# One decoder block on one core: another order of work on TensorE and ScalarE from the third score tile on, and the doubly normed rows written by ScalarE

**Profiler page.** How to read it: one execution, slowest core, us unless ns; L and a number is a source line. 1 busy time by engine, 2 the same in 40 slices (tenths; PEclk the granted TensorE clock), 3 DMA queues, 4 the chain that set the end, 5 groups by cost and what they waited for, 6 DMA issues and landing times.

```text
span 86.5 us, 2001 instructions
## 1 busy us (share of the span) xinstructions
PE 76.8 (89%) x728; PEld 65.3 (76%) x728; DVE 52.6 (61%) x165; ACT 48.4 (56%) x119; POOL 21.7 (25%) x60
## 2 busy tenths in 40 slices
PE   3976997999999995799999999999999999999910
PEld 1242464454888894699999899999999999999900
DVE  4799966968256665179781899527040406499840
ACT  0972273980837939669990932909072541288820
POOL 6926209500006074253435050050000000000000
PEclk9998589999999999999999999999999999999999
DMA  0779999943900000000000000000000000027772
GB/s 0 155 174 289 332 365 326 294 94 106 375 4 8 0 8 4 4 0 0 0 0 8 0 0 0 0 0 0 0 8 0 0 0 0 0 71 272 267 282 90
DMA packets 8250, 7.64 MB, mean 88 GB/s; under 512 B 1512, under 2 KB 6320, under 8 KB 8112
## 3 DMA queue, kind: packets, MB, share of 16 engines
q1 hardware_dynamic: 7808, 7.49, 27.5%
q10 hardware_dynamic: 432, 0.01, 0.3%
HBM read 5.40 MB, written 2.11 MB: 87 GB/s over the span
## 4 chain that ended last, share of the span: by engine, by line
PE 78%; ACT 8%; DVE 7%; issue 2%
PE ps L1137 24%; PE ps L1231 9%; PE ps L1118 6%; PE ps L1122 6%; PE ps L1119 6%; PE ps L1021 4%; PE ps L1094 3%; PE ps L1043 3%; PE ps L917 3%; PE ps L1055 3%; ACT hid L564 2%; ACT v_num L537 2%; PE ps L979 1%; PE ps L1083 1%; PE ps L955 1%
## 5 line engine op out<-in xcount | busy, mean ns | idle before, releaser
L1137 PE MATMUL ps<-w_f,hid 128*128 128x128 f32 x192 | 23.0, 275 | 0.0
L1137 PEld LDWEIGHTS ps<-w_f,hid 128*128 128x128 f32 x192 | 22.5, 192 | 0.1
L607 ACT ACTIVATE hid<-ps,ffn_cols 128x384 f32<-128x384 f32 x28 | 15.0, 587 | 13.0 <-PE ps L1122 13.0
L858 DVE SCALAR_TENSOR_TENSOR acc<-ps,gate,acc 128x128 f32<-128x128 f32 x21 | 6.3, 345 | 13.1 <-PE ps L1137 13.1
L442 POOL TENSOR_TENSOR w_lo<-w_f,w_hi 128x512 fp32r<-128x512 f32 x7 | 8.9, 1274 | 14.7 <-ACT w_hi L518 12.3
L1118 PE MATMUL ps<-hn_hi,w_hi 128*128 128x384 f32 x28 | 10.0, 358 | 0.0
L1119 PE MATMUL ps<-hn_hi,w_lo 128*128 128x384 f32 x28 | 9.4, 337 | 0.0
L1122 PE MATMUL ps<-hn_lo,w_hi 128*128 128x384 f32 x28 | 9.4, 337 | 0.0
L917 PE MATMUL ps<-still 128*128 128x512 bf16 x21 | 7.9, 484 | 1.5 <-DVE still L631 1.5
L1231 PE MATMUL ps<-tab,hot 128*128 128x256 f32 x64 | 7.8, 281 | 0.0
L1231 PEld LDWEIGHTS ps<-tab,hot 128*128 128x128 f32 x64 | 7.6, 188 | 0.0
(11 more groups left out here) (183 smaller groups left out, 117.5 us busy)
## 6 DMA issues: line engine op xcount, KB each, us to landing
w_f<-in_w SPq DMA_DIRECT2D x16, 256.0 KB, 5.4
out_y<-w_f SPq DMA_DIRECT2D x6, 256.0 KB, 2.7
cls_all<-cls_dram SPq DMA_DIRECT2D x1, 1024.0 KB, 4.5
out_y<-w_f SPq DMA_DIRECT2D x4, 128.0 KB, 2.4
wm_sb<-in_wm SPq DMA_DIRECT2D x1, 64.0 KB
emb<-in_weight SPq DMA_DIRECT2D x1, 32.0 KB, 2.7
ffn_cols<-in_ffn_columns SPq DMA_DIRECT2D x1, 20.0 KB
ends_i<-in_end_ids ACTq DMA_DIRECT2D x1, 1.0 KB, 2.7
```

The costliest lines, as they stand in the source:

```text
L607: A(hid[:, e % 2, f], ps[:, BK_UP[f], 0:ROWS], ACT.Gelu, bias=b1_col[:, e, f:f + 1]).then_inc(gelu_ready, 1)
L858: V.scalar_tensor_tensor(out=acc[:, i], in0=ps[:, down_bank(e, i), tile_cols(i)], scalar=gate[:, i, e:e + 1], in1=acc[:, i] if e else base ...
L1137: mm = M(ps[:, down_bank(e, i), tile_cols(i)], hid[:, e % 2, f, tile_cols(i)], w2_f[:, e, f], start=(f == 0), stop=(f == FT - 1))
```

**Old kernel.**

| what | value |
|---|---|
| time, median of 3 runs (lowest to highest) | 88.64 us (88.55 to 88.73) |
| the profiled execution: its time, its span | 88.19 us, 86.5 us |
| TensorE matmuls busy | 76.8 us (89% of the span) |
| VectorE / ScalarE / GpSimd busy | 52.6 / 48.4 / 21.7 us |
| chain that ended last | TensorE 78%, ScalarE 8%, VectorE 7%, issue 2% |
| TensorE busy, 17.5 to 25 / 25 to 31 / 31 to 39 / 39 to 82 us | 6.97 of 7.5 / 5.97 of 6 / 6.40 of 8 / 43.00 of 43 us |
| granted clock in those four stretches | 1.00 each |

**Task.**

```python
h = tok(weight, x, end_ids)
# attention on layernorm(h), with a second layernorm inside
A = -(Q[:, :, :, None] - K[:, :, None, :]) ** 2
P = softmax(A / d ** 0.5)
h = h + (P @ V) @ Wm + layernorm(h)
# experts on layernorm(h), again with a layernorm inside
u = layernorm(layernorm(h)) * ln_g + ln_b
logits = u @ w_r.T + b_r
hid = gelu(u @ W1[e] + b1[e]);  out[e] = hid @ W2[e] + b2[e]
h = h + layernorm(h) + sum(gate[e] * out[e] for the two best e)
```

**Modification.** On TensorE the scores of the third tile, the arguments, the turned maxima and the fillers come in another order, with other counts of fillers and two more waits, and `output(1)` stays behind `turn_rows(0)`. The row transposition of tile 2 comes ahead of the first expert's down product of tile 0. VectorE no longer has `double_norm`; ScalarE writes `hn` as scale times the value plus a bias, and GpSimd computes that bias in one more operation for each tile. ScalarE's gelus of the first expert are split in halves, and its copy `high_w1(2)` moves from ahead of the table load to behind `base_rows(1)`.

```diff
--- before.py
+++ after.py
@@ -156,6 +156,7 @@
         var3 = sb("var3", [P, NT, 2])
         rstd3 = sb("rstd3", [P, NT, 2])
         scale3 = sb("scale3", [P, NT])
+        shift2 = sb("shift2", [P, NT])
         shift3 = sb("shift3", [P, NT])
         hn = sb("hn", [P, NT, D])
         hn_t = sb("hn_t", [P, ROWS])
@@ -270,6 +271,7 @@
         logit_done = sem("logit_done")
         logit_ready = sem("logit_ready")
         coef3_ready = sem("coef3_ready")
+        shift2_ready = sem("shift2_ready")
         base_ready = sem("base_ready")
 
         w1hi_ready = sem("w1hi_ready")
@@ -469,6 +471,10 @@
                     pool.wait_ge(var3_ready, 2 * i + 2 - k)
                     G.tensor_tensor(rstd3[:, i, k:k + 1], var3[:, i, k:k + 1], neg_half[:, 0:1],
                                     ALU.pow).then_inc(rstd3_ready, 1)
+                    if k:
+                        pool.wait_ge(rstd3_ready, 2 * i + 1)
+                        G.tensor_scalar(shift2[:, i:i + 1], mv3[:, i, 0:1], rstd3[:, i, 1:2], -1.0, ALU.mult,
+                                        ALU.mult).then_inc(shift2_ready, 1)
                 pool.wait_ge(rstd3_ready, 2 * i + 2)
                 G.tensor_scalar(scale3[:, i:i + 1], rstd3[:, i, 0:1], 1.0, None, ALU.add).then_inc(coef3_ready, 1)
                 G.tensor_scalar(shift3[:, i:i + 1], mv3[:, i, 0:1], rstd3[:, i, 0:1], -1.0, ALU.mult,
@@ -547,6 +553,11 @@
                     act.wait_ge(arg_done, n + 1)
                     A(prob[:, i, g].rearrange("p s q -> p (s q)"), ps[:, BK_ARG[n % 3], 0:ROWS], ACT.Exp).then_inc(prob_ready, 1)
 
+            def norm_rows(i):
+                act.wait_ge(shift2_ready, i + 1)
+                A(hn[:, i], ps[:, BK_ATT[i], 0:P], ACT.Identity, scale=rstd3[:, i, 1:2],
+                  bias=shift2[:, i:i + 1]).then_inc(hn_ready, 1)
+
             def take_rows(i):
                 act.wait_ge(hnt_done, i + 1)
                 A(hn_t[:, tile_cols(i)], ps[:, BK_HNT, 0:P], ACT.Identity, scale=g_col, bias=b_col).then_inc(hnt_ready, 1)
@@ -558,9 +569,9 @@
                 A(base[:, i], ps[:, BK_ATT[i], 0:P], ACT.Identity, scale=scale3[:, i:i + 1],
                   bias=shift3[:, i:i + 1]).then_inc(base_ready, 1)
 
-            def first_gelu(i):
+            def first_gelu(i, chunks):
                 act.wait_ge(first_done, i + 1)
-                for f in range(FT):
+                for f in chunks:
                     A(hid[:, 0, f, tile_cols(i)], ps[:, BK_FIRST[i], f * P:(f + 1) * P], ACT.Gelu,
                       bias=b1_col[:, 0, f:f + 1]).then_inc(gelu_ready, 1)
 
@@ -580,18 +591,23 @@
             take_maxima(2)
             exps(1, (3,))
             exps(2, range(PAIRS))
-            high_w1(2)
 
             A(warm2[:], iota_part[:], ACT.Gelu)
             act.wait_ge(small_in, 16 * SMALL)
+            norm_rows(0)
             take_rows(0)
-            first_gelu(0)
+            norm_rows(1)
+            first_gelu(0, (0, 1))
             take_rows(1)
+            norm_rows(2)
+            first_gelu(0, (2, 3))
             base_rows(0)
-            first_gelu(1)
+            first_gelu(1, (0, 1))
             take_rows(2)
+            first_gelu(1, (2, 3))
             base_rows(1)
-            first_gelu(2)
+            high_w1(2)
+            first_gelu(2, range(FT))
             base_rows(2)
             high_w1(3)
             for e in range(1, E):
@@ -780,11 +796,6 @@
                 V.tensor_scalar(var3[:, i, 1:2], mv3[:, i, 1:2], 1.0 + EPS, EPS * EPS, ALU.mult, ALU.add).then_inc(var3_ready, 1)
                 V.tensor_scalar(var3[:, i, 0:1], mv3[:, i, 1:2], EPS, None, ALU.add).then_inc(var3_ready, 1)
 
-            def double_norm(i):
-                dve.wait_ge(rstd3_ready, 2 * i + 1)
-                V.tensor_scalar(hn[:, i], ps[:, BK_ATT[i], 0:P], mv3[:, i, 0:1], rstd3[:, i, 1:2], ALU.subtract,
-                                ALU.mult).then_inc(hn_ready, 1)
-
             def low_rows(i):
                 dve.wait_ge(hnt_ready, i + 1)
                 dve.wait_ge(hnhi_ready, i + 1)
@@ -798,16 +809,13 @@
             normalise(0)
             moments(0)
             invert(1)
-            double_norm(0)
             normalise(1)
             moments(1)
             invert(2)
-            double_norm(1)
             normalise(2)
             moments(2)
             low_rows(0)
             low_rows(1)
-            double_norm(2)
             low_rows(2)
             dve.wait_ge(small_in, 16 * SMALL)
             dve.wait_ge(logit_done, NT)
@@ -1155,28 +1163,33 @@
             turn_rest(0)
             turn_maxima(0)
             pe.wait_ge(vnum_ready, B * STATES)
-            keep_busy(BK_ARG[0], 1)
+            keep_busy(BK_ARG[0], 2)
             arguments(0, (0, 1, 2))
-
-            keep_busy(BK_MAXT[1], 3)
             scores(2, 0)
-            arguments(0, (3,))
-            keep_busy(BK_MAXT[1], 2)
-            scores(2, 1)
-            keep_busy(BK_MAXT[1], 2)
+
+            keep_busy(BK_MAXT[1], 1)
             turn_rest(1)
             turn_maxima(1)
-            arguments(1, (0, 1, 2))
+            arguments(0, (3,))
+            scores(2, 1)
+            pe.wait_ge(prob_ready, 2)
+            keep_busy(BK_ARG[1], 2)
+            arguments(1, (0, 1))
+
+            pe.wait_ge(negmax_ready, 2 * NT - 1)
+            keep_busy(BK_NUM[0], 1)
+            arguments(1, (2,))
             denominators(0)
+            turn_rest(2)
+            turn_maxima(2)
             arguments(1, (3,))
             numerators(0)
-            turn_rest(2)
-            turn_maxima(2)
+            arguments(2, (0, 1))
+            denominators(1)
             output(0)
-            arguments(2, (0, 1, 2))
-            denominators(1)
+            arguments(2, (2,))
+            numerators(1)
             arguments(2, (3,))
-            numerators(1)
             turn_rows(0)
             output(1)
             denominators(2)
@@ -1187,8 +1200,8 @@
             turn_rows(1)
             route(1)
             first_up(1)
+            turn_rows(2)
             down(0, (0,))
-            turn_rows(2)
             route(2)
             first_up(2)
             down(0, (1,))
```

**Effect.** Change in run time: +3.8%.

The changed kernel takes 91.98 us (median of 4 runs, 91.58 to 92.25) against 88.59 us before: 3.8% longer, a ratio of 1.038 with a 95% interval of 1.033 to 1.042. The profiled execution took 92.09 us with a span of 90.4 us.

What follows compares the result with a forecast made beforehand. A gapless TensorE chain makes the second expert's up-product start decisive: 1.0 us gained by score order, lost again by ScalarE's late rows, 0.6 us in sum, gives 89.2; clock risk shifts it to 89.3 us, range 88.3 to 90.7.

Steps and rivals of the forecast that it cites:

- The clock: Matmuls behind the new standstill: granted clock could fall as after earlier sparse work, another 1 us or more; figure shifts to 89.3.
- The standstill: TensorE ahead of the first row transposition: finished near 26.7, idle over 2 us, transposition at about 29.15 instead of 28.55.
- The smaller number of fillers: After the first arguments on TensorE: four fillers instead of seven, about 0.25 us each, part of the 1.0 us gain.
- The order of TensorE's list: Next tiles' output, denominators and numerators stand behind the transposition on TensorE, so all come about 0.5 us later.
- score order: TensorE ahead of the last exponential: fewer fillers, useful work in the maxima wait; about 1.0 us gained, exponential ending about 27.25.
- The later row writes between gelus: ScalarE carries two more row writes between gelus, delaying the third tile's rows; sum 0.6 us at the second expert.
- The other side: Exponentials end nearer 26.6, row write already waiting at the transposition: part of the 1.0 us score-order gain survives, 88.1 us.

**Why the prediction was right about the direction and wrong about the size.**

I had forecast 89.3 us, slower, with a range up to 90.7 us; it was 91.98 us. The main cause of the longer time is shown by the runs: ScalarE writes the doubly normed rows behind its 1.28 us table load, and TensorE stands for 2.44 us at the transposition with independent matmuls behind it, whereupon its clock falls to half for some 7 us. With the rows written by VectorE again, and the rest of the change in place, the kernel took 87.14 us, so the rows on ScalarE cost 4.84 us in this order. Of these, 2.26 us went with ten filler matmuls that kept the clock up (89.72 us), and 3.43 us, the clock's share included, went when the transposition was put behind independent matmuls (88.55 us); the last 1.41 us is what ScalarE's rows still cost then.

- **The clock: priced as a risk, and it was the largest term.** I knew from the trace of before that the granted clock fell to 0.50 after sparse work, and named the same as possible after the standstill "for another 1 us or more", but added only 0.1 us for it. The clock did fall, to 0.50 from 29 us on. Ten filler matmuls in the standstill, which bring nothing sooner, kept it at 1.00 and took the time to 89.72 us: the clock alone cost 2.26 us. This is the step that failed. Part of the price could have been read ahead of the run: in the kernel before, the low level lasted from about 7.9 to 11.4 us, and 3.4 us of matmuls at half speed lose up to 1.7 us (an estimate from these rows). Here the low level lasted 5.4 us beyond the start of the transposition, with 24 numerators taking 1.51 us instead of 0.84.
- **The standstill: right in kind, too early by 1.3 us.** I expected the last exponential to end 1.0 us sooner, at 27.25 us, and the transposition at 29.15 us; they came at 28.53 and 30.45 us. The way between them was right: from the last exponential's end to the end of the row write I had summed 1.85 us (load, warming, rows), and it took 1.86 us. So was the length of the standstill, "over 2 us" against 2.44 us, but by luck, since both its ends came 1.3 us late. The smaller number of fillers did give something: in the chain of waits they take 1.19 us (0.33 + 0.54 + 0.32) in place of 1.83 us (0.75 + 0.54 + 0.54), and TensorE's list up to that point ends at 28.0 us in place of 28.5 us, though not at the 26.7 us that I had put. But in the new list the last arguments stand behind the second tile's numerators, which took 0.88 us; before, they stood ahead of them. So the last exponential ends 0.3 us later than before, and the rows with it. This is read from the two traces; no run put the arguments back. I had also said that VectorE wrote the rows while ScalarE loaded the table. The trace of before shows that it wrote them earlier, beside the last exponential and the weight copy; the load began only at 28.78 us:

```profile
28.18 0.32 DVE L785 TENSOR_SCALAR hn<-ps,mv,rstd 128x128 f32<-128x128 f32 x1
```

- **The order of TensorE's list: right.** I said that output, denominators and numerators stand behind the transposition in TensorE's list and are held up by it. With the transposition put behind the numerators, and the rows as late as ever, TensorE waited 0.22 us, the clock stayed at 1.00 and the time was 88.55 us, that of before.
- **The rest of the change gains, which I did not see.** With the rows on VectorE the kernel was 1.37 us faster than before (88.51 to 87.14 us), yet the transposition of tile 0 was no earlier (28.63 against 28.55 us). The gain came behind it: the second expert's up product began at 37.7 us instead of 38.8 us, and the rest of the span was 0.3 us shorter. So it belongs to what changed behind the first transposition (the split gelus, the earlier transposition of tile 2, the moved weight copy) rather than to the score order; these were not run apart, and which of them carries it stays open.
- **The later row writes between gelus: right in kind, far too small.** I put some 0.1 us on them. From the end of tile 0's up product to the second expert's it took 5.58 us with the rows on VectorE and 6.54 us with them on ScalarE, so they cost about 1.0 us there, in good part because ScalarE stands 0.87 us for GpSimd's bias with gelus behind it. The kernel before took 6.57 us: the cost and the gain that I did not see cancel, and that the sum came out near for this stretch is luck.
- **The other side, 88.1 us if TensorE reached the transposition with the rows written already,** did not happen: the write stood behind the table load in any case. With the write moved ahead of the load, the rows came at 28.36 us, and four of ten runs took 88.29 to 88.47 us; six took 89.74 to 90.09 us, and the one of these that was traced shows a clock that fell after a standstill of 0.93 us.

Without the clock I had summed 89.2 us, and the kernel with the fillers, whose clock held, took 89.72 us: 0.5 us short, with a transposition at 30.29 us that I had put at 29.15 us. With the clock's 2.26 us on top the range was left.

**What to carry to other kernels.**

A wait on TensorE can have two prices, its own length and the slower clock of the work behind it (2.26 us here); before work is moved to another engine, look at what that engine does just ahead of it (here a table load) and what stands behind the consumer in TensorE's list. If the producer must be late, put independent matmuls ahead of the consumer: one moved line was worth 3.4 us here. The same holds for other engines that work their list in order: ScalarE's gelus stood behind a row write that waited 0.87 us. Fillers recovered only the clock's share, 2.26 us of it.

**What the runs showed of the hardware.**

The granted clock fell from 1.00 to 0.50 (from 2.4 to 1.2 GHz) after short standstills, but not by their length alone. With 0.67 us of standing at the transposition (rows on VectorE) it held, with 0.93 us (rows ahead of the table load) it fell in the traced execution, and with 2.44 us it fell while TensorE still stood. In the kernel before, TensorE stood for 0.70 us ahead of 7.66 us and the clock fell near 8 us; later it stood for 1.03 us, longer than in two of the cases with a fall, and the clock stayed at 1.00, as the stretch from 32 to 36 us shows:

```profile
7.66 0.22 PE L936 MATMUL ps<-ident,carry_row 2*128 2x2 f32 x1 [0.70 <-DVE carry_row L696]
...
33.83 0.39 PE L1083 MATMUL ps<-ffn_cols,hn_t 128*128 128x8 f32 x2 [1.03 <-ACT hn_t L552]
```

```profile
32.00:36.00 4.00, 2.97 (x27) 2.72 (x25) 1.51 (x7) 2.93 (x10) 1.58 (x4) 1.00 0.01 4
```

What else decides it, these runs do not separate. After the falls at the transposition TensorE worked almost without a break, and the level was back at about 32.3 us with the rows ahead of the load and at about 35.9 us in the changed kernel, 3.4 and 5.4 us after the transposition began.

ScalarE's identity with scale and bias ran on either side of the load of the gelu's table (at 28.36 us ahead of it, at 29.95 us behind it) in 0.44 to 0.45 us, with one load of that table in each case. The Trainium skill, "ScalarE: Activation LUTs", section "Table sets: the hidden batching unit", says that cheap functions such as identity and copy are part of every table set. The traces agree.

The load of the table took 1.28 us in every trace here. In the changed kernel it began 0.02 us after the last exponential's end (28.53, then 28.55 us), and the next activation began 0.01 us after its own end (29.83, then 29.84 us). The Trainium skill, "ScalarE: Activation LUTs", section "What ACT_TABLE_LOAD costs", gives about 1283 ns for the load and about 1380 ns of draining on top for every switch to a different set. The first agrees with these traces; the second does not show in them, where ScalarE's gaps around the load are 0.02 and 0.01 us.
